# Two fp16 weight parts in a recurrence whose output gate is scaled ahead of the tanh, on one NeuronCore

## The chip, the cores and the metric

The program runs on one core of a Trainium2 chip. The metric is the device time of one execution in microseconds (us); lower is better. Three executions of the kernel before took 905.23, 907.26 and 904.45 us, so its median is 905.23 us.

## What is computed

Four layers are added to a token array x of 32 sequences of 256 tokens of 128 numbers, each on a layer-normed copy: a graph convolution over 25 nodes, a recurrence over the 256 tokens, a graph mixing with a 256 by 256 adjacency for every sequence, and a mixture of eight experts of which each token takes two. The change is in the recurrence, which is this:

```python
def step(carry, xs):
    h, c = carry
    xi_t, xf_t, xg_t, xo_t = xs
    i_t = sigmoid(xi_t + h @ V_i)
    g_t = tanh(xg_t + h @ V_c)
    o_t = sigmoid(xo_t + h @ V_o)
    c_new = h * c + i_t * g_t
    h_new = o_t * tanh(c_new)
    return (h_new, c_new), h_new
```

The cell is carried by `h * c`, so the forget gate is not needed. A step needs the h of the step before it, so the 256 steps run one after the other.

## The kernel before, in words

The program is written for five engines, each with a queue of its own in program order: TensorE (PE), VectorE (DVE), ScalarE (ACT), GpSimd (POOL) and SyncE (SP, which issues most DMAs). They wait for one another on semaphores only. A setup and the 25-node layer come first, then the recurrence, then the graph mixing together with the routing of tokens to pairs of experts, then the experts page by page.

The recurrence runs in 32 groups of 8 steps (s = 0 to 7). The state is kept transposed: 128 hidden numbers on the partitions and the 32 sequences along the free axis. The gates' inputs from x are accumulated in PSUM for a whole group in advance (`biases`, `x_gate`), and each step adds its own V products to its 32 columns. To come near fp32, h is split into two fp16 parts, h1 and h2, and V into three bf16 parts, `vp[0..2]`. A step on the engines is:

- PE waits for h1 and issues nine matmuls of 128x128 by 128x32 (three gates by three parts of V), waits for h2 and issues six more (three gates by two parts). The candidate gate g comes first in each block and posts `g_ps`; after the gates i and o it posts `io_ps` (L760).
- ACT takes tanh of g into `GC` (L1058), the sigmoids of i and o into `S` (L1060), and, once the cell is there, its tanh into `tanh_c` (L1062).
- DVE computes the cell by one scan (L1384), then from S and tanh_c the product in fp16 as h1 (L1386) and in fp32 as hs (L1387), each times 1024; h2 = hs - h1 (L1389), which waits for hs; and h*c for the next scan (L1390), which divides by 1024 again.
- After these DVE does a piece of other work, `fill`, chosen by s: layer norm of coming tokens, the addition of h to x (`h_scaled_add`, L1318, two in s=1, each followed by statistics), layer norm of the results, scaling of the adjacency (L1366 in s=5 and 6). PE has fills of its own (transposes, L792; the gates' inputs), and ACT too (L1077 evacuates the transposed adjacency in s=6 and 7). POOL computes the powers -1/2 for the layer norms by a two-operand power on 128x2 numbers, and in the groups 2 to 21 also one or two operations that prepare the experts' weights and biases (`prepare`).

The loops of PE, ACT and DVE over the groups hold four groups in their body, on DVE eight times; PE and ACT have the first four groups written out apart, with extra work (`once`).

In the setup, POOL splits V and scales U and the biases while DVE, PE and ACT are busy with the 25-node layer, and posts `setup_ready` after it (L487), for which PE waits before the first gates' inputs. In the routing stage ACT normalises eight tiles (L1115) and then writes the tokens' numbers into the rows to be sent (L1118), and POOL waits for both before it sends a row tile (L635).

Of the kernel before, what the change touches and what calls it, by code (L numbers as in the profile page):

```python
# [18 lines left out]
BF16 = mybir.dt.bfloat16  # L19
F16 = mybir.dt.float16  # L20
# [19 lines left out]
STEPS = 8  # L40
NGRP = T // STEPS
# [3 lines left out]
SC = 1024.0  # L45
NB2 = B // 2
NF = NB2 // 2
NT = 8
# [30 lines left out]
K_TOK = K_SEL + E * E * 8  # L79
# [21 lines left out]
def build(nc, io):  # L101
    x_in, adj_in, out = io["x"], io["adj"], io["out"]

    with ExitStack() as ctx:
        def sb(name, shape, dt=F32, where=None):
            return (where or ctx).enter_context(nc.sbuf_tensor(name, shape, dt))
# [17 lines left out]
        ones = const[:, C_ONES:C_ONES + P]  # L124
# [39 lines left out]
        with ExitStack() as rec:  # L164
            X = sb("X", [P, NX, D], where=rec)
            us = sb("us", [P, 3, P], where=rec)
            vp = [sb(f"vp{i}", [P, 3, P], BF16, where=rec) for i in range(3)]
# [5 lines left out]
            tanh_c = sb("tanh_c", [P, B], where=rec)  # L173
            h1, h2 = sb("h1", [P, B], F16, where=rec), sb("h2", [P, B], F16, where=rec)
# [8 lines left out]
            tick = sb("tick", [P, 2], where=rec)  # L183
            deg, degs, dinv, sdiag = (sb(n, [P, 2], where=rec) for n in ("deg", "degs", "dinv", "sdiag"))
# [4 lines left out]
            Vr = sb("Vr", [P, 3, P], where=pre)  # L189
            wst = sb("wst", [P, E, HID], where=pre)  # L190
# [50 lines left out]
        def ring(name, n, shape, dt=F32):  # L241
# [52 lines left out]
        (io_ps, g_ps, gates_ready, cell_ready, tanh_ready, h1_ready, h32_ready, h2_ready, hc_ready,  # L294
# [3 lines left out]
            "io_ps", "g_ps", "gates_ready", "cell_ready", "tanh_ready", "h1_ready", "h32_ready", "h2_ready", "hc_ready",  # L298
# [5 lines left out]
        (ht_ps, hts_ready, c_ps, x3_ready, m_aggr, rs_ready, nb_ready, xh_ready, xhT_ps, xnT_ready, tok_ready,  # L304
# [5 lines left out]
            "tok_ready", "logits_ps", "brg_ps", "brg_ready", "dif_ready", "th_ready", "oneh_ready", "rank_ps", "rank_read",  # L310
# [119 lines left out]
        def _(pool):  # L430
            count = [0]

            def link(ins):

                count[0] += 1
                ins.then_inc(pool_chain, 1)
                pool.wait_ge(pool_chain, count[0])
# [28 lines left out]
            link(tp.tensor_copy(vp[0][:], V[:]))  # L466
            link(tp.tensor_tensor(Vr[:], V[:], vp[0][:], ALU.subtract))
            link(tp.tensor_copy(vp[1][:], Vr[:]))
            link(tp.tensor_tensor(Vr[:], Vr[:], vp[1][:], ALU.subtract))
            link(tp.tensor_copy(vp[2][:], Vr[:]))  # L470
            link(tp.tensor_scalar(us[:], U[:], SC, None, ALU.mult))

            link(tp.tensor_scalar(bst[:, 0:3, :], bst[:, 0:3, :], SC, None, ALU.mult))
# [12 lines left out]
            tp.tensor_copy(ones3[:, P:2 * P], ones[0:3, :]).then_inc(setup_ready, 1)  # L486
# [10 lines left out]
            pw = nc.gpsimd.tensor_tensor  # L497
            for G in range(2):
# [17 lines left out]
            def fold_squares():  # L516

                pool.wait_ge(squares_ready, 9)
# [109 lines left out]
            def send(F, half):  # L628

                if half == 0:  # L630
                    pool.wait_ge(slot_ready, F + 1)
                    pool.wait_ge(xh_ready, 2 * F + 2)
                    pool.wait_ge(tok_ready, F + 1)
                for i in range(half * NT // 2, (half + 1) * NT // 2):
                    pool.indirect_dma_start(xs_d, bass.IndirectOffsetOnAxis(slot[F % NBUF][:, i:i + 1], 0), stg[F % NBUF][:, i, :], None).then_inc(rows_sent[F % NBUF], 16)  # L635
# [16 lines left out]
        def _(pe):  # L652
# [13 lines left out]
            tr(PB[6][:, 0:P], gw[:], ident)  # L666
            tr(PB[6][:, P:P + NV], vrows[:], ident[0:NV, 0:NV]).then_inc(gwT_ps, 1)
# [82 lines left out]
            def four_groups(it, once):  # L750

                for q4 in range(4):
                    G, k = it * 4 + q4, q4 % 2
                    for s in range(STEPS):
# [3 lines left out]
                        def gate(q, p, h):  # L758
                            o = g_bank[k][:, cols] if q == 2 else io_v[k][:, q, cols]
                            return mm(o, vp[p][:, q, :], h[:], start=False, stop=True, skip_group_check=True)  # L760

                        pe.wait_ge(h1_ready, t + 1)
                        for q in (2, 0, 1):
                            for p in range(3):
                                gate(q, p, h1)
                        pe.wait_ge(h2_ready, t + 1)
                        for p in range(2):
                            m = gate(2, p, h2)
                        m.then_inc(g_ps, 1)
                        for q in (0, 1):  # L770
                            for p in range(2):
                                m = gate(q, p, h2)
                        m.then_inc(io_ps, 1)
# [220 lines left out]
        def _(act):  # L994
# [18 lines left out]

            act.wait_ge(dgs_ready, 1)
# [7 lines left out]
            av(gnn_wT[:], PB[6][:, 0:P], ACT.Copy)  # L1022
            av(vcols[:], PB[6][:, P:P + NV], ACT.Copy).then_inc(gwT_sb, 1)
# [27 lines left out]
            def four_groups(it, once):  # L1051
                for q4 in range(4):
                    G, k = it * 4 + q4, q4 % 2
                    for s in range(STEPS):
# [3 lines left out]
                        av(GC[:, :, 0], g_bank[k][:, cols], ACT.Tanh, scale=1 / SC)  # L1058
                        act.wait_ge(io_ps, t + 1)
                        av(S[:, :, :, 1], io_v[k][:, :, cols], ACT.Sigmoid, scale=1 / SC).then_inc(gates_ready, 1)  # L1060
# [125 lines left out]
        def _(dve):  # L1186
# [119 lines left out]
            dve.wait_ge(tiny_ready, 3)  # L1306
            dve.wait_ge(xT_ps, 1)
# [68 lines left out]
            with dve.Fori(0, NGRP // 4) as it:  # L1376
                for q4 in range(4):
                    G, k = it * 4 + q4, q4 % 2
                    for s in range(STEPS):
                        t = it * (4 * STEPS) + (q4 * STEPS + s)  # L1380
# [248 lines left out]
```

## Time and profile before

| what | value |
| --- | --- |
| median of three runs | 905.23 us |
| the profiled execution's own time | 906.34 us |
| span from its first to its last instruction | 904.5 us |
| PE busy | 736.9 us (81%) |
| DVE busy | 619.5 us (68%) |
| ACT busy | 434.5 us (48%) |
| POOL busy | 300.2 us (33%) |
| mean granted TensorE clock | 0.700 of full speed |

A row of the timeline begins with its start and its duration in us; instructions that follow each other directly under one name are merged, with their count behind an x. In square brackets stands the idle time of that engine before it and what ended it. A row of the groups has the count, then the busy time in us and the mean duration of one in ns, then the idle time before them. The ends of matmuls are modelled, their starts are not.

### The profile page before, as it was taken

How to read it: one execution, taken by the hardware profiler on the slowest of the kernel's cores; microseconds unless marked ns; L12 is line 12 of the kernel's file. 1: busy time of each engine (PE TensorE's matmuls, PEld its weight loads, DVE VectorE, ACT ScalarE, POOL GpSimd, SP SyncE). 2: the span in 40 equal slices, each digit the busy share in tenths (PEclk: the TensorE clock that was granted, in tenths of full speed). 3: DMA queues.
4: the chain of work that ended last, by engine and by line, in shares of the span. 5: the costliest groups of instructions: out<-in, count | busy, mean ns of one | idle time of the engine just before them, and what ended most of it. 6: DMA issues, size and time to landing. Idle time of an engine off the chain costs nothing.

```text
span 904.5 us, 23497 instructions
## 1 busy us (share of the span) xinstructions
PE 736.9 (81%) x7614; PEld 495.7 (55%) x7614; DVE 619.5 (68%) x3016; ACT 434.5 (48%) x1587; POOL 300.2 (33%) x467
## 2 busy tenths in 40 slices
PE   0995898888887878888888886999528999999994
PEld 0774555454444544445454454777415777777772
DVE  6334777777777777777777773698754777777773
ACT  1123554544445444444544441565505666767672
POOL 5600121222222222221111111288871444444443
PEclk9996655555555555555555556898757999999997
DMA  5990111111101110110111103465232323333320
GB/s 138 179 288 17 31 43 35 42 38 33 41 29 41 35 41 30 39 41 29 41 35 41 41 18 126 143 203 195 89 107 67 83 84 88 85 87 85 89 72 1
DMA packets 78702, 66.69 MB, mean 74 GB/s; under 512 B 8541, under 2 KB 75364, under 8 KB 78612
## 3 DMA queue, kind: packets, MB, share of 16 engines
q1 hardware_dynamic: 71011, 52.65, 21.3%
q0 software_dynamic: 5984, 12.74, 4.0%
q8 instruction: 35, 0.57, 0.3%
q10 hardware_dynamic: 1642, 0.49, 0.2%
q14 instruction: 30, 0.25, 0.1%
HBM read 40.28 MB, written 27.32 MB: 75 GB/s over the span
## 4 chain that ended last, share of the span: by engine, by line
PE 43%; DVE 22%; ACT 15%; POOL 9%; issue 8%; DMA 1%; SPq 0%; DVEq 0%; POOLq 0%; ACTq 0%
PE pb L760 10%; DVE pb L1384 7%; POOL xs_d L635 7%; ACT tanh_c L1062 5%; DVE h L1386 5%; ACT GC L1058 4%; PE pb L956 3%; PE pb L951 3%; PE pb L971 3%; ACT S L1060 3%; PE pb L792 2%; PE pb L957 2%; PE pb L958 2%; PE pb L973 2%; PE pb L972 2%
## 5 line engine op out<-in xcount | busy, mean ns | idle before, releaser
L760 PEld LDWEIGHTS pb<-h,vp 128*128 128x128 bf16 x3840 | 141.1, 105 | 193.8 <-DVE h L1386 186.1
L760 PE MATMUL pb<-h,vp 128*128 128x32 f16 x3840 | 171.0, 190 | 57.5 <-DVE h L1386 41.8
L647 POOL DMA_INDIRECT out<-outb,out_i x91 | 89.0, 978 | 129.2 <-DVE outb L1557 125.9
L1058 ACT ACTIVATE GC<-pb 128x32 f32<-128x32 f32 x256 | 51.3, 200 | 143.8 <-PE pb L760 143.8
L738 PE MATMUL pb<-xbuf,us 128*128 128x256 f32 x198 | 116.7, 695 | 0.0
L1545 DVE SCALAR_TENSOR_TENSOR glo<-Gl,pw,ghi 128x512 f16<-128x512 f32 x91 | 68.4, 752 | 63.8 <-ACT ghi L1175 63.8
L1384 DVE TENSOR_TENSOR_SCAN pb<-S,GC 128x64 f32<-128x64 f32 x256 | 77.1, 301 | 40.0 <-ACT S L1060 26.5
L1062 ACT ACTIVATE tanh_c<-pb 128x32 f32<-128x32 f32 x256 | 50.5, 197 | 94.0 <-DVE pb L1384 94.0
L1386 DVE SCALAR_TENSOR_TENSOR h<-S,tanh_c 128x32 f16<-128x32 f32 x256 | 49.2, 192 | 67.3 <-ACT tanh_c L1062 67.3
L1169 ACT ACTIVATE Gl<-pb,pw 128x512 f32<-128x512 f32 x91 | 62.5, 687 | 59.3 <-PE pb L958 59.3
L635 POOL DMA_INDIRECT xs_d<-stg,slot x64 | 62.6, 979 | 27.8 <-issue 18.5
L605 POOL TENSOR_TENSOR dinv<-degs,mhalf 128x2 f32<-128x2 f32 x32 | 22.2, 694 | 141.0 <-DVE degs L1339 141.0
L956 PE MATMUL pb<-xT,w 128*128 128x128 f16 x364 | 68.1, 225 | 0.0
L957 PE MATMUL pb<-xT,w 128*128 128x128 f16 x364 | 67.3, 222 | 0.0
L958 PE MATMUL pb<-xT,w 128*128 128x128 f16 x364 | 67.2, 222 | 0.0
L1175 ACT ACTIVATE ghi<-Gl,pw 128x512 f16<-128x512 f32 x91 | 65.7, 722 | 2.9
L971 PE MATMUL pb<-w,ghi 128*128 x364 | 66.6, 222 | 0.0
L973 PE MATMUL pb<-w,glo 128*128 x364 | 65.7, 219 | 0.0
L972 PE MATMUL pb<-w,ghi 128*128 x364 | 65.7, 219 | 0.0
L610 POOL TENSOR_TENSOR ve_x<-mv_x,eps 128x2 f32<-128x2 f32 x32 | 6.2, 195 | 168.9 <-DVE mv_x L1373 168.9
L1060 ACT ACTIVATE S<-pb 128x64 f32<-128x64 f32 x256 | 58.2, 228 | 0.0
L1389 DVE TENSOR_TENSOR h<-hs,h 128x32 f16<-128x32 f32 x256 | 51.6, 202 | 8.9
(314 smaller groups left out, 1655.7 us busy)
## 6 DMA issues: line engine op xcount, KB each, us to landing
Xp<-xs_d SPq DMA_DIRECT2D x91, 130.0 KB, 2.1
adjn<-in_adj SPq DMA_DIRECT2D x32, 256.0 KB, 2.6
x_d<-x2s SPq DMA_DIRECT2D x33, 128.0 KB, 1.8
y_d<-ys SPq DMA_DIRECT2D x33, 128.0 KB, 1.8
yr<-y_d SPq DMA_DIRECT2D x16, 256.0 KB, 3.3
x2r<-x_d SPq DMA_DIRECT2D x16, 256.0 KB, 4.1
X<-in_x SPq DMA_DIRECT2D x4, 912.0 KB, 16.4
xs_d<-zrow SPq DMA_DIRECT2D x1, 3640.0 KB, 13.3
```

The lines of the kernel that those rows point to most:

```text
L635: pool.indirect_dma_start(xs_d, bass.IndirectOffsetOnAxis(slot[F % NBUF][:, i:i + 1], 0), stg[F % NBUF][:, i, :], None).then_inc(rows_sent ...
L647: pool.indirect_dma_start(out_rows, bass.IndirectOffsetOnAxis(out_i[t % 4][:, 0:1], 0), outb[t % 4][:], None, bounds_check=B * T - 1, oob_ ...
L738: mm(o, us[:, q, :], xbuf[:], start=False, stop=False, skip_group_check=True)
L760: return mm(o, vp[p][:, q, :], h[:], start=False, stop=True, skip_group_check=True)
L956: mm(o, w1[c][0][:, bass.ds(v, P)], x[:, 0:P], start=False, stop=False, skip_group_check=True)
L957: mm(o, w1[c][0][:, bass.ds(v, P)], x[:, P:], start=False, stop=False, skip_group_check=True)
L971: mm(o, gh[:, 2 * j + c, :], w2[c][0][:, bass.ds(v, P)], start=False, stop=False, skip_group_check=True)
L1058: av(GC[:, :, 0], g_bank[k][:, cols], ACT.Tanh, scale=1 / SC)
L1060: av(S[:, :, :, 1], io_v[k][:, :, cols], ACT.Sigmoid, scale=1 / SC).then_inc(gates_ready, 1)
L1062: av(tanh_c[:], CC[:, :, 1], ACT.Tanh).then_inc(tanh_ready, 1)
L1384: v.tensor_tensor_scan(scan_flat(CC), scan_flat(S[:, 0]), scan_flat(GC[:]), 0.0, ALU.mult, ALU.add).then_inc(cell_ready, 1)
L1386: v.scalar_tensor_tensor(out=h1[:], in0=S[:, 1, :, 1], scalar=SC, in1=tanh_c[:], op0=ALU.mult, op1=ALU.mult).then_inc(h1_ready, 1)
```

## The change

V is multiplied by a power of two for each partition, computed by POOL from the root of the sum of the squares of V, and split into two fp16 parts in place of three bf16 parts. The square sum comes from one ACT instruction, one more PE matmul (between two transposes of the setup) and one more ACT copy. The other scale, 1024, becomes 2^14, and h is scaled for each partition by `hscale`, and back by `hback`, both 128x1 operands. A step then has nine matmuls: six with h1 (three gates by two parts) and three with h2 (the upper part alone); `g_ps` is posted by the first matmul after the wait for h2, `io_ps` by the third. On DVE a new instruction, So = o * hscale, stands between the scan and the wait for tanh; h1 and hs become plain products of So and tanh_c; `h*c` and `h_scaled_add` take `hback` as a 128x1 operand where a constant stood. DVE's loop holds two groups in its body and runs 16 times. POOL does all its work on V after its other setup, and `setup_ready` moves behind that; DVE waits for it too. In the routing stage the tokens' numbers are written after the fourth of the eight tiles, and the semaphore `tok_ready` and its wait are gone.

```diff
+            link(ts(vn[:, 0:1], vn[:, 0:1], 2.0 ** 11, None, ALU.mult))
...
+            link(ts(hback[:], vn[:, 0:1], 1 / GS, None, ALU.mult))
+            link(pw(hscale[:], hback[:], vn[:, 2:3], ALU.pow))
...
+            link(ts(V[:], V[:], vn[:, 0:1], None, ALU.mult))
+            link(tp.tensor_copy(vp[0][:], V[:]))
+            link(pw(Vr[:], V[:], vp[0][:], ALU.subtract))
+            tp.tensor_copy(vp[1][:], Vr[:]).then_inc(setup_ready, 1)
...
             tr(PB[6][:, 0:P], gw[:], ident)
+            pe.wait_ge(squares_ready, 1)
+            mm(PB[6][:, P + NV:P + NV + 1], ones, vsq[:], start=True, stop=True, skip_group_check=True)
             tr(PB[6][:, P:P + NV], vrows[:], ident[0:NV, 0:NV]).then_inc(gwT_ps, 1)
...
                         pe.wait_ge(h1_ready, t + 1)
                         for q in (2, 0, 1):
-                            for p in range(3):
+                            for p in range(2):
                                 gate(q, p, h1)
                         pe.wait_ge(h2_ready, t + 1)
-                        for p in range(2):
-                            m = gate(2, p, h2)
-                        m.then_inc(g_ps, 1)
-                        for q in (0, 1):
-                            for p in range(2):
-                                m = gate(q, p, h2)
-                        m.then_inc(io_ps, 1)
+                        gate(2, 0, h2).then_inc(g_ps, 1)
+                        gate(0, 0, h2)
+                        gate(1, 0, h2).then_inc(io_ps, 1)
...
-                    if i % 4 == 3:
+                    if i == 3:
                         a.then_inc(xh_ready, 1)
-                av(tile[:, :, 2 * P + 2:], bc(kons[:, K_TOK + NT * F:K_TOK + NT * (F + 1)].unsqueeze(2), [P, NT, 2]), ACT.Copy).then_inc(tok_ready, 1)
+                        av(tile[:, :, 2 * P + 2:], bc(kons[:, K_TOK + NT * F:K_TOK + NT * (F + 1)].unsqueeze(2), [P, NT, 2]), ACT.Copy)
+                a.then_inc(xh_ready, 1)
...
-                return v.scalar_tensor_tensor(out=x2s[:, i, :], in0=PB[5][:, i * P:(i + 1) * P], scalar=1 / SC,
+                return v.scalar_tensor_tensor(out=x2s[:, i, :], in0=PB[5][:, i * P:(i + 1) * P], scalar=hback[:],
...
-            with dve.Fori(0, NGRP // 4) as it:
-                for q4 in range(4):
-                    G, k = it * 4 + q4, q4 % 2
+            with dve.Fori(0, NGRP // 2) as it:
+                for q2 in range(2):
+                    G, k = it * 2 + q2, q2
...
                         v.tensor_tensor_scan(scan_flat(CC), scan_flat(S[:, 0]), scan_flat(GC[:]), 0.0, ALU.mult, ALU.add).then_inc(cell_ready, 1)
+                        v.tensor_scalar(So[:], S[:, 1, :, 1], hscale[:], None, ALU.mult).then_inc(so_ready, 1)
+                        dve.wait_ge(so_ready, t + 1)
                         dve.wait_ge(tanh_ready, t + 1)
-                        v.scalar_tensor_tensor(out=h1[:], in0=S[:, 1, :, 1], scalar=SC, in1=tanh_c[:], op0=ALU.mult, op1=ALU.mult).then_inc(h1_ready, 1)
-                        v.scalar_tensor_tensor(out=hs[k][:, cols], in0=S[:, 1, :, 1], scalar=SC, in1=tanh_c[:], op0=ALU.mult, op1=ALU.mult).then_inc(h32_ready, 1)
+                        v.tensor_tensor(h1[:], So[:], tanh_c[:], ALU.mult).then_inc(h1_ready, 1)
+                        v.tensor_tensor(hs[k][:, cols], So[:], tanh_c[:], ALU.mult).then_inc(h32_ready, 1)
                         dve.wait_ge(h32_ready, t + 1)
                         v.tensor_tensor(h2[:], hs[k][:, cols], h1[:], ALU.subtract).then_inc(h2_ready, 1)
-                        v.scalar_tensor_tensor(out=GC[:, :, 1], in0=hs[k][:, cols], scalar=1 / SC, in1=CC[:, :, 1], op0=ALU.mult, op1=ALU.mult).then_inc(hc_ready, 1)
+                        v.scalar_tensor_tensor(out=GC[:, :, 1], in0=hs[k][:, cols], scalar=hback[:], in1=CC[:, :, 1], op0=ALU.mult, op1=ALU.mult).then_inc(hc_ready, 1)
```

## Rows read from the trace of the kernel before

**Rows 1.** Windows: length, busy us of PE, PEld, DVE, ACT, POOL; clock; DMA, GB/s.
```profile
200.00:300.00 100.00, 82.16 (x947) 48.90 (x948) 76.24 (x417) 46.50 (x243) 26.06 (x61) 0.50 0.13 37
```

**Rows 2.** Timeline of one step with s=1, DVE and ACT.
```profile
436.23 0.19 DVE L1386 SCALAR_TENSOR_TENSOR h<-S,tanh_c 128x32 f16<-128x32 f32 x1 [0.26 <-ACT tanh_c L1062]
436.34 0.18 DVE L1387 SCALAR_TENSOR_TENSOR hs<-S,tanh_c 128x32 f32<-128x32 f32 x1
...
436.56 0.19 DVE L1389 TENSOR_TENSOR h<-hs,h 128x32 f16<-128x32 f32 x1
436.66 0.18 DVE L1390 SCALAR_TENSOR_TENSOR GC<-hs,pb 128x32 f32<-128x32 f32 x1
436.79 0.49 DVE L1318 SCALAR_TENSOR_TENSOR x2s<-pb,X 128x128 f32<-128x128 f32 x2
...
437.07 0.20 ACT L1058 ACTIVATE GC<-pb 128x32 f32<-128x32 f32 x1 [0.48 <-PE pb L760]
...
437.18 0.23 ACT L1060 ACTIVATE S<-pb 128x64 f32<-128x64 f32 x1
437.19 0.28 DVE L1336 BATCH_NORM_STATS2 st_x<-X 128x6 f32 x1
437.44 0.30 DVE L1384 TENSOR_TENSOR_SCAN pb<-S,GC 128x64 f32<-128x64 f32 x1
...
437.77 0.20 ACT L1062 ACTIVATE tanh_c<-pb 128x32 f32<-128x32 f32 x1 [0.37 <-DVE pb L1384]
437.87 0.38 ACT L1045 ACTIVATE xbuf<-pb 128x256 f32<-128x256 f32 x1
```

**Rows 3.** The same step's gate matmuls: before h2, after it, after its first.
```profile
436.48 0.42 PE L760 MATMUL pb<-h,vp 128*128 128x32 f16 x9
...
436.80 0.34 PE L760 MATMUL pb<-h,vp 128*128 128x32 f16 x6
...
436.85 0.29 PE L760 MATMUL pb<-h,vp 128*128 128x32 f16 x5
```

**Rows 4.** Groups: one DVE operation with a constant, and with a 128x1 operand.
```profile
L1554 DVE SCALAR_TENSOR_TENSOR ra<-pb,Xp 128x128 f32<-128x128 f32 x91 | 31.3, 344 | 0.0
...
L1318 DVE SCALAR_TENSOR_TENSOR x2s<-pb,X 128x128 f32<-128x128 f32 x66 | 16.1, 286 | 0.5 <-PE pb L814 0.5
```

**Rows 5.** Timeline from s=5 into s=6 of the same group.
```profile
444.12 0.34 DVE L1366 TENSOR_SCALAR adjs<-adjn,dinv 128x256 f32<-128x256 f32 x1
...
444.52 0.69 PE L792 MATMUL pb<-const,adjs 128*128 128x128 f32 x2 [0.28 <-DVE adjs L1366]
...
445.10 0.19 DVE L1386 SCALAR_TENSOR_TENSOR h<-S,tanh_c 128x32 f16<-128x32 f32 x1 [0.26 <-ACT tanh_c L1062]
...
445.36 0.62 ACT L1077 ACTIVATE adjT<-pb,dinv 128x128 f32 x2
...
445.95 0.20 ACT L1058 ACTIVATE GC<-pb 128x32 f32<-128x32 f32 x1
```

**Rows 6.** Timeline at s=7 of a group that ends DVE's loop body.
```profile
433.81 0.69 POOL L612 TENSOR_TENSOR rs_x<-ve_x,mhalf 128x2 f32<-128x2 f32 x1
433.89 0.30 DVE L1384 TENSOR_TENSOR_SCAN pb<-S,GC 128x64 f32<-128x64 f32 x1 [0.43 <-ACT S L1060]
```

**Rows 7.** Timeline of two places where POOL and DVE work at once.
```profile
182.98 0.91 POOL L532 TENSOR_TENSOR pw<-expo,mone 128x3 f32<-128x3 f32 x1
...
183.51 0.34 DVE L1310 TENSOR_SCALAR ys<-x2s,mv_y,rs_y 128x128 f32<-128x128 f32 x1
...
326.64 0.72 POOL L584 TENSOR_TENSOR bb<-bb,bbr 48x256 f32<-48x256 f32 x1
326.69 0.72 DVE L1389 TENSOR_TENSOR h<-hs,h 128x32 f16<-128x32 f32 x1
```

**Rows 8.** Timeline of the setup: a small transpose on PE, and POOL's long wait.
```profile
30.15 0.28 PE L667 MATMUL pb<-const,vrows 17*128 17x17 f32 x1
...
79.99 0.20 POOL L500 TENSOR_TENSOR ve_x<-mv_x,eps 128x2 f32<-128x2 f32 x1 [41.66 <-DVE mv_x L1295]
```

More of the change, by code:

```diff
@@ L45 @@
 SC = 1024.0
+GS = 2.0 ** 14
 NB2 = B // 2
@@ L166, in build @@
             us = sb("us", [P, 3, P], where=rec)
-            vp = [sb(f"vp{i}", [P, 3, P], BF16, where=rec) for i in range(3)]
+            vp = [sb(f"vp{i}", [P, 3, P], F16, where=rec) for i in range(2)]
             adjn = [sb(f"adjn{i}", [P, 2, T], where=rec) for i in range(2)]
@@ L173, in build @@
             tanh_c = sb("tanh_c", [P, B], where=rec)
+            So = sb("So", [P, B], where=rec)
             h1, h2 = sb("h1", [P, B], F16, where=rec), sb("h2", [P, B], F16, where=rec)
@@ L183, in build @@
             tick = sb("tick", [P, 2], where=rec)
+            hscale, hback = sb("hscale", [P, 1], where=rec), sb("hback", [P, 1], where=rec)
             deg, degs, dinv, sdiag = (sb(n, [P, 2], where=rec) for n in ("deg", "degs", "dinv", "sdiag"))
@@ L189, in build @@
             Vr = sb("Vr", [P, 3, P], where=pre)
+            vsq, vn = sb("vsq", [P, 1], where=pre), sb("vn", [P, 4], where=pre)
             wst = sb("wst", [P, E, HID], where=pre)
@@ L292, in build @@
             "state_ready", "var_a", "rstd_a", "dgs_ready", "dgr_ready", "rstd_first", "var_first", "tiny_ready"))
-        (io_ps, g_ps, gates_ready, cell_ready, tanh_ready, h1_ready, h32_ready, h2_ready, hc_ready,
+        (io_ps, g_ps, gates_ready, cell_ready, tanh_ready, h1_ready, so_ready, h32_ready, h2_ready, hc_ready,
          xn_ready, xT_ps, xbuf_ready, hT_ps, x2_ready, x2_stored, y_stats, y_aggr, y_rstd, y_ready, y_stored,
@@ L297, in build @@
             sem(n) for n in (
-            "io_ps", "g_ps", "gates_ready", "cell_ready", "tanh_ready", "h1_ready", "h32_ready", "h2_ready", "hc_ready",
+            "io_ps", "g_ps", "gates_ready", "cell_ready", "tanh_ready", "h1_ready", "so_ready", "h32_ready", "h2_ready", "hc_ready",
             "xn_ready", "xT_ps", "xbuf_ready", "hT_ps", "x2_ready", "x2_stored", "y_stats", "y_aggr", "y_rstd",
@@ L302, in build @@
         adj_loaded = [sem(f"adj_loaded{i}") for i in range(2)]
-        (ht_ps, hts_ready, c_ps, x3_ready, m_aggr, rs_ready, nb_ready, xh_ready, xhT_ps, xnT_ready, tok_ready,
+        (ht_ps, hts_ready, c_ps, x3_ready, m_aggr, rs_ready, nb_ready, xh_ready, xhT_ps, xnT_ready,
          logits_ps, brg_ps, brg_ready, dif_ready, th_ready, oneh_ready, rank_ps, rank_read, count_ps, slot_ready, wrg_ready,
@@ L309, in build @@
             "ht_ps", "hts_ready", "c_ps", "x3_ready", "m_aggr", "rs_ready", "nb_ready", "xh_ready", "xhT_ps", "xnT_ready",
-            "tok_ready", "logits_ps", "brg_ps", "brg_ready", "dif_ready", "th_ready", "oneh_ready", "rank_ps", "rank_read",
+            "logits_ps", "brg_ps", "brg_ready", "dif_ready", "th_ready", "oneh_ready", "rank_ps", "rank_read",
             "count_ps", "slot_ready", "wrg_ready", "beta_ready", "beta_ps", "bsum_ready", "prep_ready", "squares_ready", "folded_ready",
@@ L465, in _ @@
             pool.wait_ge(ld_lstm, 16 * 10)
[L466 to L473, printed above, removed]
+            link(tp.tensor_scalar(us[:], U[:], GS, None, ALU.mult))
+            link(tp.tensor_scalar(bst[:, 0:3, :], bst[:, 0:3, :], GS, None, ALU.mult))
             link(tp.tensor_copy(bpa[0][:], bst[:]))
@@ L485, in _ @@
             link(tp.tensor_copy(ones3[:, 0:P], ones[0:3, :]))
-            tp.tensor_copy(ones3[:, P:2 * P], ones[0:3, :]).then_inc(setup_ready, 1)
+            link(tp.tensor_copy(ones3[:, P:2 * P], ones[0:3, :]))
             tp.memset(zrow[:], 0.0)
@@ L497, in _ @@
             pw = nc.gpsimd.tensor_tensor
+            ts = tp.tensor_scalar
+            link(tp.memset(vn[:, 1:2], 0.5))
+            link(tp.memset(vn[:, 2:3], -1.0))
+            link(pw(vn[:, 0:1], vn[:, 0:1], vn[:, 1:2], ALU.pow))
+            link(ts(vn[:, 0:1], vn[:, 0:1], 1e-9, None, ALU.add))
+            link(pw(vn[:, 0:1], vn[:, 0:1], vn[:, 2:3], ALU.pow))
+            link(ts(vn[:, 0:1], vn[:, 0:1], 2.0 ** 11, None, ALU.mult))
+            link(ts(vn[:, 3:4], vn[:, 0:1], float(2 ** 23 + 1), None, ALU.mult))
+            link(pw(vn[:, 0:1], vn[:, 0:1], vn[:, 3:4], ALU.subtract))
+            link(pw(vn[:, 0:1], vn[:, 0:1], vn[:, 3:4], ALU.add))
+            link(ts(vn[:, 0:1], vn[:, 0:1], 0.5, None, ALU.max))
+            link(ts(hback[:], vn[:, 0:1], 1 / GS, None, ALU.mult))
+            link(pw(hscale[:], hback[:], vn[:, 2:3], ALU.pow))
+            link(ts(vn[:, 3:4], hscale[:], float(2 ** 23 + 1), None, ALU.mult))
+            link(pw(hscale[:], hscale[:], vn[:, 3:4], ALU.subtract))
+            link(pw(hscale[:], hscale[:], vn[:, 3:4], ALU.add))
+            link(ts(V[:], V[:], vn[:, 0:1], None, ALU.mult))
+            link(tp.tensor_copy(vp[0][:], V[:]))
+            link(pw(Vr[:], V[:], vp[0][:], ALU.subtract))
+            tp.tensor_copy(vp[1][:], Vr[:]).then_inc(setup_ready, 1)
             for G in range(2):
@@ L516, in fold_squares @@
             def fold_squares():
-                pool.wait_ge(squares_ready, 9)
+                pool.wait_ge(squares_ready, 10)
                 link(pw(sqh[:], sq[:, :, 0:2], sq[:, :, 2:4], ALU.add))
@@ L632, in send @@
                     pool.wait_ge(xh_ready, 2 * F + 2)
-                    pool.wait_ge(tok_ready, F + 1)
                 for i in range(half * NT // 2, (half + 1) * NT // 2):
@@ L1012, in _ @@
                 act.dma_start(dst, src).then_inc(ld_small, 16)
+            act.wait_ge(ld_lstm, 16 * 10)
+            av(squared[:, 0:3 * P], V[:].rearrange("p q d -> p (q d)"), ACT.Square, accum_out=vsq[:]).then_inc(squares_ready, 1)
             act.wait_ge(dgs_ready, 1)
@@ L1022, in _ @@
             av(gnn_wT[:], PB[6][:, 0:P], ACT.Copy)
+            av(vn[:, 0:1], PB[6][:, P + NV:P + NV + 1], ACT.Copy)
             av(vcols[:], PB[6][:, P:P + NV], ACT.Copy).then_inc(gwT_sb, 1)
@@ L1057, in four_groups @@
                         act.wait_ge(g_ps, t + 1)
-                        av(GC[:, :, 0], g_bank[k][:, cols], ACT.Tanh, scale=1 / SC)
+                        av(GC[:, :, 0], g_bank[k][:, cols], ACT.Tanh, scale=1 / GS)
                         act.wait_ge(io_ps, t + 1)
-                        av(S[:, :, :, 1], io_v[k][:, :, cols], ACT.Sigmoid, scale=1 / SC).then_inc(gates_ready, 1)
+                        av(S[:, :, :, 1], io_v[k][:, :, cols], ACT.Sigmoid, scale=1 / GS).then_inc(gates_ready, 1)
                         act.wait_ge(cell_ready, t + 1)
@@ L1306, in _ @@
             dve.wait_ge(tiny_ready, 3)
+            dve.wait_ge(setup_ready, 1)
             dve.wait_ge(xT_ps, 1)
@@ L1374, in fill @@
                     ins.then_inc(x_aggr, 1)
-            with dve.Fori(0, NGRP // 4) as it:
-                for q4 in range(4):
-                    G, k = it * 4 + q4, q4 % 2
+            with dve.Fori(0, NGRP // 2) as it:
+                for q2 in range(2):
+                    G, k = it * 2 + q2, q2
                     for s in range(STEPS):
-                        t = it * (4 * STEPS) + (q4 * STEPS + s)
+                        t = it * (2 * STEPS) + (q2 * STEPS + s)
                         cols = slice(s * B, (s + 1) * B)
```

## The prediction

> **What bounds the kernel now.** I read the page's chain first, which alternates PE, DVE and ACT through the whole recurrence, then the windows, then one step in the timeline. In a hundred microseconds of the recurrence PE is busy for 82 and yet runs at a granted clock of 0.50, the 1.2 GHz level [rows 1]; the other engines have room too. No engine is the bound: a latency chain is. Take the step that starts at 436.23 [rows 2]. h1 starts at 436.23, hs at 436.34, and h2, which waits for hs, at 436.56, ending at 436.75. On PE nine h1 matmuls start from 436.48 on; the six for h2 start at 436.80 [rows 3]. The pace of PE is what decides the change: nine matmuls last from 436.48 to 436.90, and less one modelled duration of 0.19 that is eight steps of about 0.027. The ninth therefore starts at about 436.69 and leaves PE free at 436.72, before h2 is even written. **PE already waits for h2**, for about 0.08 us in each step. Behind it, g's tanh starts at 437.07, the sigmoids at 437.18, the scan at 437.44, tanh of the cell at 437.77, and the next h1 0.26 after the scan's end [rows 2]. A step takes about 1.775 us, and there are 256.
>
> **Matmuls removed.** Three of the six that go are h1 matmuls. They end in a wait for h2, so their 3 x 0.027 us buy nothing: PE only waits longer. The three h2 matmuls count. g_ps moves from the second matmul after the wait to the first. The first starts at 436.80, the second at 436.85 [rows 3], 0.05 later where the pace is 0.027: the first is held by 0.02 on its way, as its longer modelled duration has it, and ends one pace ahead of the second. So g's tanh starts 0.027 earlier. io_ps moves from the sixth to the third, which is 3 x 0.027 = 0.08 earlier. The sigmoids now start 0.11 after tanh, which is just the four matmuls (0.107) that lie between the two posts; with io_ps early, ACT's own pace takes over. Tanh of the cell has the same form, and the copy behind it starts 0.10 later [rows 2]; these starts are rounded, and I take 0.095. So the sigmoids, the scan, and the next h1 come 0.027 + 0.012 = **0.039 us earlier**. The bounds are 0.027 (ACT cannot go faster than now) and 0.08 (it follows io_ps).
>
> **So, and the products.** So is one more DVE instruction on every step, in the 0.26 us in which DVE waits for tanh. I cost it at nothing. Its duration is about that of a 128x32 operation, 0.18, plus the price of a 128x1 operand, below: 0.24. DVE starts a following instruction about 0.08 before the one ahead ends (two additions of 0.286 take 0.49 together [rows 2, 4]), so So ends 0.16 after the scan; a wait for DVE's own result takes 0.04 (hs ends at 436.52, h2 starts at 436.56). That is 0.20 of 0.26. If the cover were gone, each 0.01 us too much would cost 2.6 us. h1 and hs as plain products cost what they cost: h2, a plain product's form, takes the 0.19 of h1 [rows 2].
>
> What could hold So up is POOL. h2 took 0.72 in place of 0.19 beside a POOL operation on 48x256 that had begun 0.05 earlier [rows 7], so the two do block each other. But a one-source scaling by DVE ran its usual 0.34 wholly inside a POOL power of 0.91 on 128x3 [rows 7], and POOL's regular work in the recurrence is of that small kind. I take no delay. The Trainium skill, "SBUF — State Buffer", section "Who interferes with whom", says that a one-source VectorE operation in a two-port mode and a GpSimd operation lock each other out for the whole instruction. By that rule So would wait for the powers; the trace disagrees for small ones (0.34 us, undelayed) and agrees for large ones (0.72 us).
>
> **128x1 operands in place of constants.** The same operation, with a first source in PSUM and 128x128 numbers, takes 286 ns with a constant and 344 with a 128x1 operand [rows 4]: 0.058 us more, and the next instruction comes that much later too. h*c gets it in every step, the two additions of s=1 also. h*c itself is not awaited until the scan. What moves is DVE's fill behind it. Ahead of the scan DVE has up to 0.43 us to spare in other s [rows 6]; in s=1 it hasn't. There the statistics start at 437.19 and the scan could follow 0.20 later, at 437.39; it waits for the sigmoids and starts at 437.44 [rows 2]. With three times 0.058 the statistics start at 437.365 and the scan at 437.565: **0.125 later** than now, where the sigmoids would have allowed 0.039 earlier. Bounds for this: 0.039 earlier (the operand's load hides behind the wait of the first addition) and 0.15 later.
>
> In s=0 the fill is nearly as long, but has only the 0.058 of h*c added; I leave its 0.039 in (bound: none of it). In s=5 the scaling of the adjacency moves from 444.12 to 444.18, so PE's transposes, ACT's two copies (445.36, 0.62 for both) and with them the next g tanh at 445.95 move [rows 5]. ACT is free for it about 0.1 before the second copy's end; that is now 445.88 and becomes 445.94, against 445.88 wanted by PE. So **s=6 gains nothing** (bounds: 0.039 gained, 0.02 lost).
>
> **The loop of DVE.** Sixteen ends of the body instead of eight. At such an end DVE waits 0.43 us for the sigmoids before the next scan [rows 6], as at s=7 elsewhere, so the jump hides in it. Nothing; the cover would have to be used up first.
>
> **Setup and routing.** POOL loses five operations on V and gains 19, most on 128x1; it then waits 41.66 us for DVE [rows 8], which hides anything under that, the later setup_ready included. On PE one matmul of one column stands in the setup's chain; the nearest row is a transpose of 0.28 [rows 8]. I take 0.3 us, between 0 and 0.5. In the routing stage one short ACT instruction (ACT's of that size take 0.2 [rows 2]) moves into the first path, once: 0.1, between -0.2 (a wait less on POOL's queue) and 0.3. POOL's prepare operations shift by 0.1 against h2; which DVE instruction they then block I can't tell: 0, within 1.5 us either way.
>
> **Sum.** A group of eight steps: six (s = 0, 2, 3, 4, 5, 7) x -0.039, one (s=6) x 0, one (s=1) x +0.125 = -0.109 us; 32 groups: -3.5. With +0.3 and +0.1 it is **-3.1 us**. The profiled execution took 906.34 us, 1.1 above the median of the three, so it would become 903.2, and the median 905.23 becomes **902.1**. About 0.3%, or 2.7 us, is what a measurement of this kernel can tell from no change, so the forecast lies just beyond it, at the edge.
>
> **Rivals.**
>
> *The operand costs nothing here.* Then s=1 and s=6 gain like the others: 8 x 0.039 x 32 = 10 us, less 0.4: **895.6 us**. For it: the additions wait for a semaphore, in which a load could hide. Against: the 58 ns stand in the duration, which starts after the wait [rows 4]. 22%.
>
> *The change doesn't shorten the step.* ACT starts the sigmoids no faster than now, or the first matmul after a wait is really as late as the second. With 0.027 in place of 0.039 a group gains 6 x 0.027 - 0.125 = 0.037, in all 1.2, less 0.4: **904.4**; with none of it, 909.6. For it: PE was waiting for h2 already. 15%.
>
> *So waits for POOL's powers, and the kernel becomes slower.* Place: s=7, where POOL's power runs from 433.81 to 434.50 and the scan starts at 433.89 [rows 6]. Locked out until 434.56 (POOL moves by 0.06 as well), So would end near 434.77, and h1 would start at 434.81 instead of the 434.41 of the forecast: 0.39 per group, 12.5 us in all, **914.6**. It decides from 0.1 us per group on, where it eats the gain. This is the rule of that page. Against it: the undelayed 0.34 [rows 7]. 15%.
>
> **How the numbers follow.** The forecast has 48%, with its own range of 899.5 to 904.5; its centre lies at the bound, so I give 27 of it to faster and 21 to the same. The first rival's 22 go to faster, the second's 15 to the same (12) and slower (3), the third's 15 to slower. Faster 0.49, same 0.33, slower 0.18. The range takes in the first rival with 1 us below it, and on the other side nearly all of the second: 894.5 to 909.
>
> **What would show it.** Right: in most steps g's tanh 0.57 after PE's first gate matmul instead of 0.59 or 0.60, and the sigmoids less than 0.10 behind it, no longer 0.107; DVE busy up to the scan in s=1, with h_scaled_add near 344 ns and steps of 1.9 us there, 1.735 elsewhere; So ended before tanh. Wrong: h_scaled_add still at 286 ns; a step whose h1 starts on So's end and not on tanh; So of 0.5 us beside POOL; a gap at the end of DVE's shorter loop.

## The result and the profile after

The changed kernel takes 915.82 us in the median of eight executions (914.31 to 916.78); the kernel before took 906.68 in eight executions beside it. The ratio is 1.0103, with a 95% interval of 1.009 to 1.0116: about 9 us slower, where 3 us faster was forecast, and beyond the upper end of the range. The profiled execution has a span of 914.5 us, against 904.5.

Where the 9.9 us of the span (before rounding) lie is read from the line of h1, whose first and last start bound the recurrence. In the view by source line a row has the count, then the shortest, median and longest duration in ns, then the first and last start in us. Before:

```profile
L1386 DVE SCALAR_TENSOR_TENSOR h<-S,tanh_c x256: 191/192/194, 87.9 to 546.3; 128x32 f16<-128x32 f32 x128
L1389 DVE TENSOR_TENSOR h<-hs,h x256: 191/192/719, 88.3 to 546.6; 128x32 f16<-128x32 f32 x128
```

After, h1, the new So, h2, and the one instruction that the line of the second wait left in the trace:

```profile
L1409 DVE TENSOR_TENSOR h<-So,tanh_c x256: 191/193/194, 89.2 to 556.3; 128x32 f16<-128x32 f32 x128
L1406 DVE TENSOR_SCALAR So<-S,hscale x256: 164/215/226, 88.8 to 555.9; 128x32 f32<-128x32 f32 x128
L1412 DVE TENSOR_TENSOR h<-hs,h x256: 191/191/194, 89.5 to 556.7; 128x32 f16<-128x32 f32 x128
L1408 DVEq EVENT_SEMAPHORE  x256: 21/21/21, 89.1 to 556.3; - x128
```

From first to last h1 the recurrence takes 467.1 us in place of 458.4, 8.7 more; the setup ahead of it is 1.3 longer; what follows the recurrence takes 358.1 us, 358.2 before, so the routing stage changed by nothing. The loss is in the recurrence, in every step. The windows over the hundred microseconds of [rows 1] show PE less busy (75.60 us, where it was 82.16; 609 recorded matmuls instead of 947) and DVE more (83.66 instead of 76.24), at the same clock:

```profile
200.00:300.00 100.00, 75.60 (x609) 39.21 (x609) 83.66 (x464) 45.02 (x240) 25.99 (x61) 0.50 0.13 36
```

One step with s=1, from the timeline of DVE and ACT, as in [rows 2]:

```profile
443.61 0.19 DVE L1409 TENSOR_TENSOR h<-So,tanh_c 128x32 f16<-128x32 f32 x1 [0.21 <-ACT tanh_c L1081]
...
444.05 0.24 DVE L1413 SCALAR_TENSOR_TENSOR GC<-hs,hback,pb 128x32 f32<-128x32 f32 x1
444.21 0.60 DVE L1339 SCALAR_TENSOR_TENSOR x2s<-pb,hback,X 128x128 f32<-128x128 f32 x2
444.43 0.20 ACT L1077 ACTIVATE GC<-pb 128x32 f32<-128x32 f32 x1 [0.53 <-PE pb L780]
444.52 0.22 ACT L1079 ACTIVATE S<-pb 128x64 f32<-128x64 f32 x1
444.73 0.28 DVE L1357 BATCH_NORM_STATS2 st_x<-X 128x6 f32 x1
444.93 0.28 DVE L1405 TENSOR_TENSOR_SCAN pb<-S,GC 128x64 f32<-128x64 f32 x1
445.12 0.21 DVE L1406 TENSOR_SCALAR So<-S,hscale 128x32 f32<-128x32 f32 x1
445.24 0.20 ACT L1081 ACTIVATE tanh_c<-pb 128x32 f32<-128x32 f32 x1 [0.49 <-DVE pb L1405]
...
445.54 0.19 DVE L1409 TENSOR_TENSOR h<-So,tanh_c 128x32 f16<-128x32 f32 x1 [0.21 <-ACT tanh_c L1081]
```

Much of it is as forecast: g's tanh 0.82 after h1 (0.84 before), the sigmoids 0.09 behind it (0.11), So ended at 445.33, well ahead of tanh's end at 445.44. But h1 starts only at 445.54, 0.10 after tanh's end. In the step of [rows 2] it was 0.03: tanh ended at 437.97 and h1 started at 438.00. The chain of waits names what stands between. A row has start, length and what; "DVEq" is DVE's sequencer. Before, at the end of the step of [rows 2], and after, for another step:

```profile
437.77 0.21 ACT tanh_c L1062
437.98 0.02 issue
438.00 0.20 DVE h L1386
```

```profile
441.51 0.21 ACT tanh_c L1081
441.72 0.03 issue
441.74 0.02 DVEq L1408
441.76 0.04 issue
441.81 0.19 DVE h L1409
```

h1 now has two waits in the source, for So (L1407) and for tanh (L1408). In the trace the wait written last, the one for tanh, is an instruction by itself, of 0.02 us, and after it come another 0.04 before h1 starts. The wait written first leaves no row of its own: in the trace it is carried by h1. So the late event, tanh, is awaited by an instruction that stands ahead of h1, and h1's own start comes after.

### The profile page after: what moved, and what is told of

Its sections match the earlier page's. It is cut to its first block, busy times and chain, and to the rows that moved or that the text cites. A ratio compares the mean times of both kernels' runs of the same rounds, so it can differ in the third digit from the quotient of the medians.

```text
span 914.5 us, 20982 instructions
## 1 busy us (share of the span) xinstructions
PE 716.6 (78%) x6080; PEld 455.6 (50%) x6080; DVE 662.6 (72%) x3272; ACT 432.5 (47%) x1591; POOL 307.6 (34%) x481
## 4 chain that ended last, share of the span: by engine, by line
PE 39%; DVE 25%; ACT 12%; issue 12%; POOL 9%; DMA 1%; DVEq 1%; SPq 0%; POOLq 0%; ACTq 0%
DVE pb L1405 7%; POOL xs_d L653 7%; PE pb L780 6%; ACT tanh_c L1081 5%; DVE h L1409 5%; PE pb L972 3%; PE pb L967 3%; PE pb L987 3%; ACT GC L1077 3%; PE pb L808 2%; PE pb L974 2%; PE pb L973 2%; PE pb L989 2%; PE pb L988 2%; PE pb L983 2%
## 5 line engine op out<-in xcount | busy, mean ns | idle before, releaser
L780 PEld LDWEIGHTS pb<-h,vp 128*128 128x128 f16 x2304 | 101.1, 107 | 228.9 <-DVE h L1409 203.7
L780 PE MATMUL pb<-h,vp 128*128 128x32 f16 x2304 | 149.5, 192 | 73.1 <-DVE h L1409 65.8
L1409 DVE TENSOR_TENSOR h<-So,tanh_c 128x32 f16<-128x32 f32 x256 | 49.3, 192 | 53.2 <-ACT tanh_c L1081 53.2
L1413 DVE SCALAR_TENSOR_TENSOR GC<-hs,hback,pb 128x32 f32<-128x32 f32 x256 | 61.6, 241 | 0.0
L808 PE MATMUL pb<-const,adjs 128*128 128x128 f32 x128 | 44.1, 448 | 18.3 <-DVE adjs L1387 18.3
```

The costliest lines, as they stand in the source:

```text
L1409: v.tensor_tensor(h1[:], So[:], tanh_c[:], ALU.mult).then_inc(h1_ready, 1)
```

## Experiments

Each kernel ran beside the kernel before on the same chip; that one took medians of 907.83 us (the first four runs), 906.93 (the next four) and 907.06 (the last). Lengths of steps, from one h1's start to the next, in us, median over the groups behind the first four:

| kernel | usual | s=1 | s=6 |
| --- | --- | --- | --- |
| before | 1.775 | 1.778 | 1.776 |
| after | 1.800 | 1.928 | 1.802 |
| waits swapped | 1.734 | 1.860 | 1.772 |
| swapped, constants | 1.734 | 1.734 | 1.731 |
| swapped, statistics in s=6, POOL waits | 1.734 | 1.732 | 1.799 |

**The two waits in the other order.** Nothing else differs from the change.

```diff
-                        dve.wait_ge(so_ready, t + 1)
                         dve.wait_ge(tanh_ready, t + 1)
+                        dve.wait_ge(so_ready, t + 1)
```

> The changed kernel with its two waits ahead of h1 in the other order: tanh_ready first, so_ready second. Theory (the wait for tanh stands in a semaphore instruction of its own, with the wait for So on h1 behind it, and that order costs h1 about 0.07 us): the semaphore instruction now waits for So, which is over 0.1 us before tanh; h1 starts 0.03 us after tanh's end as in the kernel before, all 256 steps are 0.068 us shorter, 17.4 us less than the changed kernel: about 898. Rival (a second wait costs h1 0.07 us in either order): no change, 916. Rival (So or the plain-product form of h1 is what is late): no change, 916.

Measured: 899.9 us (899.64 to 902.61), ratio 0.9921 (0.9898 to 0.9945). The same number of instructions, and 16 us less than the change. The recurrence is 452.0 us long:

```profile
L1409 DVE TENSOR_TENSOR h<-So,tanh_c x256: 191/191/194, 89.5 to 541.5; 128x32 f16<-128x32 f32 x128
L1408 DVEq EVENT_SEMAPHORE  x256: 21/21/21, 89.4 to 541.4; - x128
```

The separate instruction is still there and still 21 ns, but it now waits for So, which is early, and passes while tanh runs. In the chain h1 follows tanh by 0.02 again:

```profile
437.76 0.21 ACT tanh_c L1081
437.97 0.02 issue
437.99 0.19 DVE h L1409
```

Steps are 0.066 shorter than in the change (1.800 to 1.734). That the order and not So, its operand or its place decides is shown.

What counts is which wait the trace has in the separate row. The scan has two waits in the source as well (L1403 for h*c, L1404 for the sigmoids), and there too the late event's is written last; yet the scan starts 0.03 after the sigmoids' end (472.45 to 472.48, in rows shown further down). The row ahead of it is one that calculates in a register, and in the trace this one carries the wait for h*c, the early event:

```profile
L1404 DVEq ALU_OP  x256: 40/40/52, 85.5 to 540.4; - x128
```

**A satisfied wait in the kernel before, ahead of tanh's and behind it.** To see the order without So, one wait that is long fulfilled (for the setup's state) was added to the kernel before:

```diff
+                        dve.wait_ge(state_ready, 3)
                         dve.wait_ge(tanh_ready, t + 1)
```

> The kernel before, with one more wait on DVE in each step, for a semaphore that was full long ago (state_ready), ahead of the wait for tanh in the program. Nothing else is changed. Theory of the order: the new wait goes onto h1 and the wait for tanh into an instruction of its own; h1 starts 0.10 us after tanh's end in place of 0.03, 256 x 0.068 = 17 us more: about 924. Rival (So is to blame, not the waits): no change, 907.

Measured: 942.92 us, ratio 1.0388 (1.0361 to 1.0415). And behind it:

```diff
                         dve.wait_ge(tanh_ready, t + 1)
+                        dve.wait_ge(state_ready, 3)
```

> The kernel before with the same additional wait, but behind the wait for tanh in the program. Theory of the order: the semaphore instruction then holds the wait that is long fulfilled, the wait for tanh stays on h1: no change, 907. Rival (a second wait costs h1 in either order): as with the wait ahead, about 924.

Measured: 926.49 us, ratio 1.0208 (1.0164 to 1.0252). Usual steps take 1.850 with the wait ahead (+0.075, 256 of which make 19 us) and 1.780 with it behind (+0.005). The order's price is confirmed. Both totals, however, are some 19 us above what was expected, and neither theory had that. It lies at the ends of DVE's loop: the last step of each body takes 4.1 to 4.7 us instead of 1.78. At such an end DVE stands idle, with nothing that the profile shows to wait for (with the wait ahead, then behind; rows of the timeline):

```profile
404.17 0.30 DVE L1384 TENSOR_TENSOR_SCAN pb<-S,GC 128x64 f32<-128x64 f32 x1 [3.30 <-issue]
```

```profile
390.70 0.30 DVE L1384 TENSOR_TENSOR_SCAN pb<-S,GC 128x64 f32<-128x64 f32 x1 [2.82 <-issue]
```

**The matmuls alone.** The kernel before with nine matmuls a step, and the rest of it as it was. It leaves out the third part of V, and the second part's product with h2.

```diff
                         for q in (2, 0, 1):
-                            for p in range(3):
+                            for p in range(2):
                                 gate(q, p, h1)
...
```

> The kernel before with the nine matmuls of the change and nothing else of it; it leaves out the third part of V and the second part's product with h2. Prediction's term for the matmuls: 0.039 us per step, here in s=1 and s=6 too, since no 128x1 operand is added: 256 x 0.039 = 10 us less, 897. Rival (ACT starts the sigmoids no faster than now): 0.027 per step, 7 us less, 900. Rival (PE waits for h2 anyway and nothing is gained): 907.

Measured: 897.03 us (896.78 to 897.9), ratio 0.9887 (0.9861 to 0.9913). Steps of 1.733 to 1.736 in every s but one, 0.041 less than before, where 0.039 was forecast; the one is s=4 (1.754), where POOL's preparing falls. The term of the matmuls is right.

**DVE's loop put back to four groups.** With the waits swapped, so that So is harmless, the body of 16 steps becomes one of 32 again.

```diff
-            with dve.Fori(0, NGRP // 2) as it:
-                for q2 in range(2):
+            with dve.Fori(0, NGRP // 4) as it:
+                for q4 in range(4):
...
```

> The change with its two waits swapped (899.9 us), and DVE's loop put back to four groups in its body, 8 passes; nothing else. Theory: a body of four groups with So and its wait in it is longer than what stays loaded, as in the runs with one wait more, and its instructions are fetched anew in every pass: the instruction queue has some 65 packets instead of 30, the last step of a body takes 4.1 to 4.7 us instead of 1.73, seven times some 2.6 us: 917 to 919 us. The halved loop is then what makes room for So. Rival: the loop's length costs nothing, and the long steps of the run with one wait more came from the wait itself: 900 us, no step over 1.9 us.

Measured: 919.02 us, ratio 1.0128 (1.0105 to 1.0151), 19 us above the run with the shorter body. The seven inner ends of the body take 4.03 to 4.47 us. DVE ends its statistics at 502.35 and starts the next scan at 505.06, with the sigmoids done at 502.64 (timeline, all engines):

```profile
502.20 0.15 DVE L1394 BATCH_NORM_AGGREGATE mv_x<-st_x 128x2 f32<-128x6 f32 x1
...
502.42 0.22 ACT L1079 ACTIVATE S<-pb 128x64 f32<-128x64 f32 x1
...
505.06 0.30 DVE L1405 TENSOR_TENSOR_SCAN pb<-S,GC 128x64 f32<-128x64 f32 x1 [2.71 <-issue]
```

The DMA queue that brings instructions shows why. In the view of the DMAs over 200 to 530 us (packets, MB, share), with the body of two groups and then of four:

```profile
q14 instruction: 2, 0.02, 0.0%
```

```profile
q14 instruction: 30, 0.25, 0.2%
```

The kernel before has 2 packets there as well; over the whole span it has 30, the two kernels with a wait more and this one 65. The trace records 315 instructions of DVE in one pass of the body before (240 of them calculate, the rest are waits, register and branch instructions), 347 with one wait more a step, 379 here. At 315 nothing is fetched anew in a pass, at 347 it is, and DVE stands still for 2.7 to 3.3 us each time; two of the packets start in the stop shown. Where between the two the limit lies, and whether the count alone or also the place of the code decides, wasn't tried. So the shorter loop isn't a detail: with So in it, a body of four groups would have cost another 19 us. The Trainium skill, "Runtime: NRT & Kernel Launch", section "Instruction fetch mechanics", says that a taken branch to a place outside the part of the program that is loaded makes the engine wait for a DMA fetch. The trace agrees, with 2.71 us for one such jump.

**Constants in place of hback.** The waits swapped, and in `h*c` and the two additions a constant where the 128x1 operand stands; the output is scaled otherwise.

```diff
-                return v.scalar_tensor_tensor(out=x2s[:, i, :], in0=PB[5][:, i * P:(i + 1) * P], scalar=hback[:],
+                return v.scalar_tensor_tensor(out=x2s[:, i, :], in0=PB[5][:, i * P:(i + 1) * P], scalar=1 / GS,
...
-                        v.scalar_tensor_tensor(out=GC[:, :, 1], in0=hs[k][:, cols], scalar=hback[:], in1=CC[:, :, 1], op0=ALU.mult, op1=ALU.mult).then_inc(hc_ready, 1)
+                        v.scalar_tensor_tensor(out=GC[:, :, 1], in0=hs[k][:, cols], scalar=1 / GS, in1=CC[:, :, 1], op0=ALU.mult, op1=ALU.mult).then_inc(hc_ready, 1)
```

> The change with its two waits swapped (899.9 us), with constants in place of the 128x1 operand hback in h*c and in the two additions of s=1; the numbers that come out are scaled otherwise, the work is the same. Theory of the prediction: three operands of 0.058 us each make the step of s=1 0.125 longer (1.860 against 1.735): with constants it takes 1.735, 32 x 0.125 = 4.0 us less, 896 us; h*c 0.18 instead of 0.24 and the other steps unchanged. Rival: the step of s=1 is long for another reason (the additions' wait for PE or for the store): 900 us, s=1 still 1.86.

Measured: 897.8 us (895.37 to 898.62), ratio 0.989 (0.987 to 0.9909). The step s=1 takes 1.734, as expected, and s=6 drops from 1.772 to 1.731, which wasn't expected of this run, but is what the prediction had said of s=6: 0.058 of h*c push the adjacency's copies of ACT against the next tanh. Per step h*c is 0.18 again:

```profile
452.87 0.18 DVE L1413 SCALAR_TENSOR_TENSOR GC<-hs,pb 128x32 f32<-128x32 f32 x1
```

The medians of time differ by 2.1 us from the run with the waits swapped, the recurrences by 3.7 (448.3 and 452.0). Of the 4.0 expected for s=1 and the 1.3 for s=6, some 0.9 go to s=4, where POOL's preparing meets DVE at other instructions: h2 takes up to 0.76 us there, and never over 0.19 with the operands (mean step of s=4 1.844, with the operands 1.811, both without the first four groups). Another 0.5 is missing because s=1 takes some 2.04 in the first four groups of either run.

**Statistics moved out of s=1.** In the program the two additions of s=1 are followed by the statistics of one coming tile only; those of the other stand in s=6. Here, with the waits swapped, the first go to s=6 and the second to s=7.

```diff
                 if s == 1:
...
-                    v.bn_stats(st_x[:, 0, :], x_tile(2))
...
                 if s == 6:
-                    v.bn_stats(st_x[:, 1, :], x_tile(3)).then_inc(x_stats, 1)
+                    v.bn_stats(st_x[:, 0, :], x_tile(2))
                 if s == 7:
+                    v.bn_stats(st_x[:, 1, :], x_tile(3)).then_inc(x_stats, 1)
```

> The change with its two waits swapped, with the statistics of the next tokens moved out of s=1: those of the first tile from s=1 to s=6, those of the second from s=6 to s=7. Theory: the step of s=1 is bound by DVE's work between h1 and the next scan; without the 0.28 us of the statistics it takes 1.735 again, while s=6 (bound by ACT's copies) and s=7 (0.43 us to spare) do not get longer: 896 us. Rival: in s=7 the statistics push the sums for POOL back, POOL's power comes late for the norm of s=0, and step s=0 takes back 0.1 us or more: 899 us or above.

Measured: 902.82 us (901.8 to 903.42), ratio 0.9951 (0.9933 to 0.9968): no gain, and neither theory named the main cause. s=1 takes 1.733, as wanted; but every second step of s=7, the one at the end of the body, takes 2.066, 0.33 too long, and the 15 of these that lie between two h1 make 5.1 us. The s=7 inside the body takes 1.733. The rival's effect is there too, but small: eight steps of s=0 take 1.80 to 1.83, 0.7 us in all. The timeline there, first with the waits swapped alone (s=7 inside a body), then here at the end of a body:

```profile
472.01 0.15 DVE L1394 BATCH_NORM_AGGREGATE mv_x<-st_x 128x2 f32<-128x6 f32 x1
472.48 0.30 DVE L1405 TENSOR_TENSOR_SCAN pb<-S,GC 128x64 f32<-128x64 f32 x1 [0.33 <-ACT S L1079]
```

```profile
459.55 0.22 ACT L1079 ACTIVATE S<-pb 128x64 f32<-128x64 f32 x1
...
459.66 0.15 DVE L1394 BATCH_NORM_AGGREGATE mv_x<-st_x 128x2 f32<-128x6 f32 x1
460.14 0.30 DVE L1405 TENSOR_TENSOR_SCAN pb<-S,GC 128x64 f32<-128x64 f32 x1 [0.33 <-ACT S L1079]
```

Both scans show the same idle time and the same releaser, and only the first was waiting for it: there the sigmoids ended at 472.45. Here they were done at 459.77, 0.37 before the scan, so what is left is DVE's own jump, 0.33 us from the last instruction of the body to the first. The loop's branch (L1397) confirms it: with the waits swapped alone it starts 0.28 ahead of the last instruction of a body, here only 0.01 ahead, at 459.65, because the wait for the second statistics now stands just before it; from the branch to the scan it is 0.50 us. The jump is free only behind a wait of that length, and the statistics had used up the cover.

**POOL waits in the setup.** The run before, and POOL starts its scaling of U and the biases only when DVE is through with its products.

```diff
             pool.wait_ge(ld_lstm, 16 * 10)
+            pool.wait_ge(R_ready, 2)
```

> The run with the statistics moved, and in the setup POOL waits for DVE's second adjacency product (as late as it began these operations before the change, about) ahead of its scaling of U and the biases. Theory: the first h1 comes 1.3 to 1.6 us later than in the kernel before because POOL's work on the biases, no longer behind the five operations on V, now runs beside DVE's two-source operations and both slow down; apart again, DVE's five products take 2.9 us instead of 4.9 and the first h1 comes at 88.0 to 88.4 instead of 89.2 to 89.5: 895 us, about 1 us below the run without that wait. Rival: the one matmul for the square sum and what follows from it make the whole difference: no change.

Measured: 898.77 us (898.01 to 899.91), ratio 0.9904 (0.9887 to 0.9922), 4 us below the run without it, of which the profile shows 2.3; about 1 was expected, with the first h1 at 88.0 to 88.4. It comes at 86.3 us; it came at 88.8 in the run without the wait, and at 87.9 in the kernel before. DVE's five products with the degrees, in the kernel after and in this one:

```profile
L1249 DVE TENSOR_TENSOR adjT<-const,adjT x5: 341/854/1864, 19.7 to 24.2; 25x192 f32<-25x192 f32 x2, 25x800 f32<-25x800 f32 x1, 25x288 f32<-25x288 f32 x1, 25x224 f32<-25x224 f32 x1
```

```profile
L1250 DVE TENSOR_TENSOR adjT<-const,adjT x5: 338/372/978, 19.3 to 21.1; 25x192 f32<-25x192 f32 x2, 25x800 f32<-25x800 f32 x1, 25x288 f32<-25x288 f32 x1, 25x224 f32<-25x224 f32 x1
```

With POOL at work beside them the largest took 1.86 us, without it 0.98. In the timeline the five lasted 2.90 us before the change, 4.85 after, 2.19 here. The change had taken POOL's five operations on V out of the way, and so brought more of its operations on the biases under these products, two subtractions among them.

**Both statistics in s=6.** As the run before, with s=7 as it was.

```diff
                 if s == 6:
                     v.bn_stats(st_x[:, 0, :], x_tile(2))
+                    v.bn_stats(st_x[:, 1, :], x_tile(3)).then_inc(x_stats, 1)
                 if s == 7:
-                    v.bn_stats(st_x[:, 1, :], x_tile(3)).then_inc(x_stats, 1)
```

> The run with the statistics moved and POOL waiting in the setup, but both statistics now in s=6 and none in s=7. Theory: the 0.33 us that the end of the loop's body takes are hidden only while DVE has that much to spare in s=7; with the second statistics there it had not, and each of 16 ends cost 0.33 (the steps of 2.066). With s=7 as it was, these steps take 1.735 again, s=1 stays at 1.735, and s=6 becomes some 0.06 longer than 1.772, since DVE has about 0.07 to spare there and gets 0.2 less by the overlap of ACT's lateness: 899.9 - 32 x 0.065 - 2.5 for the setup = 895.3 us. Rival: the long steps at the ends come from the power on POOL that starts later, or the statistics cost s=6 their full 0.2 (32 x 0.2 = 6.4): 899 us or above.

Measured: 893.81 us (891.91 to 895.35), ratio 0.9856 (0.9834 to 0.9878). No step at the end of a body is long any more; s=6 takes 1.799, 0.027 more, of the 0.065 allowed for. The recurrence takes 449.1 us:

```profile
L1410 DVE TENSOR_TENSOR h<-So,tanh_c x256: 191/192/194, 86.4 to 535.5; 128x32 f16<-128x32 f32 x128
```

This version computes all that the change computes and beats both kernels: 1.4% faster than before, 2.4% than the change.

## Why the prediction was wrong

**Wrong: the wait that came with So.** The step that failed is "So, and the products", with "I cost it at nothing"; none of the rivals and none of the signs of being wrong named what came. So itself was costed rightly: it takes 0.215 us, ends before tanh, and no step waits for it. But the term counted the time until So is ready, and not that h1 has two waits now. "The next h1 0.26 after the scan's end" was carried over unchanged, and it became 0.33 (445.21 to 445.54): of the 0.10 from tanh's end to h1, 0.07 is new, in every step. Against the order swapped it costs 15.2 us over the recurrence (467.1 less 452.0). The prediction's "0.01 us too much would cost 2.6 us" gives 17 for 0.066; the difference is mostly s=6, where ACT's copies bound the step (1.772 swapped, 1.802 not).

**Right: the matmuls.** 0.039 us forecast, 0.041 measured in the run with the matmuls alone and, with the order swapped, in s = 0, 2, 3, 4 and 5. **Right: s=6 gains nothing** (1.772, before 1.776), and for the reason named: with the order swapped g's tanh starts 0.86 after h1 there, straight behind ACT's copy, where it is 0.82 in other steps, and with constants s=6 gains the same as the others. **Right in kind, too large: s=1.** Forecast 0.125 longer than before; with the order swapped it is 0.082. The statistics start 1.11 after h1 there (460.75 to 461.86), 0.15 later than the 0.96 of [rows 2], and not the 0.175 of three operands: h*c moves the first addition by 0.037 and not by 0.058, the two additions cost 0.054 and 0.060 (medians over the groups behind the first four). The other 0.018 lies behind it: the scan takes 0.28 there in place of 0.30. Together this makes 1.4 us in all. **Right: the loop of DVE** costs nothing, and its cover was named; a run that used the cover up paid 0.33 for each end. What wasn't seen is what the shorter loop is for.

**Mis-sized: the setup.** 0.3 forecast for PE's one matmul, 1.3 measured (the first h1 came at 87.9 to 88.9 in the four runs with the setup before, at 88.8 to 89.5 in the five with that of the change). The prediction looked at POOL's wait of 41.66 us [rows 8] and held its work hidden under that. It did not ask beside which of DVE's operations POOL's work now runs, once five operations are gone ahead of it. **Routing**: 0.1 forecast, nothing seen.

With the order swapped the span is 4.4 us below that of before (904.5 to 900.1), where 3.1 was forecast: recurrence -6.4 (forecast -3.5), setup +1.6 (+0.3), the rest +0.4 (+0.1). Of the recurrence, the medians by s explain 5.5; the other 0.9 lies in single steps of s=4 and s=7, most of them in the groups with POOL's preparing, for which the forecast had left 1.5 either way.

**The rivals.** The third one's time, 914.6, is close to what came out, but by chance: So took at most 226 ns in 256 steps, behind s=7 too, where POOL's power of 0.69 to 0.78 us ran beside it; So was not held up. Its mechanism, the rule on one-source operations that the page "SBUF — State Buffer" of the Trainium skill gives in "Who interferes with whom", doesn't show for these small operations. The 0.72 us of h2 [rows 7], which the prediction took as agreeing with it, and the products of the setup (1.86 against 0.98 us) are of operations with two inputs. But beside POOL's preparing a one-source scaling of DVE, which takes 0.34 in [rows 7], took 0.47 and ended 0.09 after POOL's operation (the kernel after):

```profile
303.40 0.92 POOL L599 TENSOR_SCALAR bb<-bp,kons 48x256 f32<-48x256 bf16 x1
303.94 0.47 DVE L1331 TENSOR_SCALAR ys<-x2s,mv_y,rs_y 128x128 f32<-128x128 f32 x1
```

With the waits swapped So met such an operation once, a POOL copy on 48x256, and took 0.31.

The first rival fell with s=1 (the operands do cost), the second with the run of the matmuls alone.

## What to carry to other kernels

When an instruction needs two events, look in the trace for the instruction that stands alone on the line of a wait: the event it waits for must be the early one. For h1, in the kernels here, it was the wait written last, so the late event's wait has to be written ahead of the other; at the scan, where a register is calculated for a wait, the order in the source did not tell it. When code is added to a loop's body, ask whether the body still stays loaded, and read the instruction queue's packets inside the loop. And where one engine loses work, see what its next work now runs beside.

## What the runs showed that had not been expected

Two waits cost by their order: 0.066 to 0.075 us a step with the late event's wait written last, 0.005 with it written first. A body of DVE's loop whose 315 recorded instructions cost nothing stands still for 2.7 to 3.3 us a pass at 347. A jump back without such a stop still takes 0.33 us from the last instruction of the body to the first, 0.50 from the branch, seen only where no wait covers it.
